# Reordering the routing of the last token groups: an earlier second table, ranks moved by one product, scatters in a row

**Profile.** The page is one execution under the profiler, slowest core; times in us unless marked ns, Lnnn a source line. Parts: engine busy times, 40 slices in busy tenths (PEclk is TensorE's granted clock), DMA queues, the critical chain, the costliest instruction groups (busy, mean ns, idle before and its releaser), DMA issues.

```text
span 227.9 us, 5993 instructions
## 1 busy us (share of the span) xinstructions
PE 201.5 (88%) x1698; PEld 158.7 (70%) x1698; DVE 154.2 (68%) x561; ACT 146.2 (64%) x379; POOL 126.6 (56%) x160
## 2 busy tenths in 40 slices
PE   7989999999999999999889779959699797799950
PEld 2678888888765555455328679849689697789850
DVE  1477777787667999999997776556266355354663
ACT  3487788888667687777654668647356447456551
POOL 8425241523794217766728645855646485765585
PEclk9999999999999999999999979999979999979997
DMA  3999999999990001101176647736756565474010
GB/s 107 211 366 414 411 412 408 410 409 402 267 231 1 0 6 36 36 33 41 42 226 177 170 123 193 197 109 167 205 138 152 150 203 158 139 179 106 23 38 6
DMA packets 28416, 40.45 MB, mean 177 GB/s; under 512 B 3497, under 2 KB 18126, under 8 KB 28384
## 3 DMA queue, kind: packets, MB, share of 16 engines
q1 hardware_dynamic: 26112, 35.80, 50.0%
q0 software_dynamic: 2272, 4.27, 5.5%
HBM read 17.95 MB, written 22.56 MB: 178 GB/s over the span
## 4 chain that ended last, share of the span: by engine, by line
PE 74%; ACT 7%; issue 5%; another core or an unknown queue 4%; DVE 4%; DMA 2%; POOL 2%; ACTq 1%; SPq 0%; DVEq 0%
PE pair L312 18%; PE pair L807 16%; PE pair L820 9%; PE bank L654 6%; ACT qfeat L983 3%; PE bank L820 3%; PE bank L734 3%; PE pair L757 3%; PE pair L734 3%; PE pair L800 2%; PE pair L699 2%; POOL out_dram L562 2%; PE pair L624 2%; PE bank L634 2%
## 5 line engine op out<-in xcount | busy, mean ns | idle before, releaser
L983 ACT ACTIVATE qfeat<-pair,w_sb 128x128 f32<-128x128 f32 x156 | 44.8, 371 | 28.5 <-PE pair L807 14.8
L807 PE MATMUL pair<-xsT,w_slot 128*128 128x128 f32 x312 | 44.4, 288 | 3.4 <-ACT xsT L973 1.9
L807 PEld LDWEIGHTS pair<-xsT,w_slot 128*128 128x128 f32 x312 | 40.0, 201 | 5.5 <-issue 3.3
L543 POOL DMA_INDIRECT sorted_rows<-x,dest x32 | 32.3, 1010 | 19.3 <-DVE dest L1211 7.6
L820 PE MATMUL pair<-w_sb,qfeat 128*128 x232 | 33.7, 292 | 3.0 <-ACT qfeat L983 2.5
L312 PE MATMUL pair<-wkv_part,xT_all 128*128 128x256 f32 x192 | 33.6, 320 | 1.1 <-ACT vals L906 0.8
L571 POOL TENSOR_TENSOR ksum<-kfeat 128x512 f32<-128x512 f32 x12 | 16.6, 1379 | 30.7 <-DVE kfeat L1071 30.7
L820 PEld LDWEIGHTS pair<-w_sb,qfeat 128*128 128x128 f32 x232 | 30.8, 206 | 3.8 <-issue 3.8
L562 POOL DMA_INDIRECT out_dram<-x_all x26 | 26.2, 1009 | 11.5 <-DVE x_all L1332 5.8
L312 PEld LDWEIGHTS pair<-wkv_part,xT_all 128*128 128x128 f32 x192 | 28.3, 188 | 4.4 <-issue 4.3
L312 PE MATMUL pair<-xT_all,wq_part 128*128 128x512 f32 x72 | 24.3, 456 | 0.0
(11 more groups left out here) (195 smaller groups left out, 399.2 us busy)
## 6 DMA issues: line engine op xcount, KB each, us to landing
sorted_rows<-pad_rows SPq DMA_DIRECT2D x11, 1584.0 KB, 22.0
w_slot<-in_L_ffn_w_dram SPq DMA_DIRECT2D x39, 256.0 KB
x_all<-in_L_attn_x_dram SPq DMA_DIRECT2D x8, 256.0 KB, 5.4
w_sb<-in_L_ffn_w_dram SPq DMA_DIRECT2D x4, 512.0 KB, 13.8
x_all<-sorted_rows SPq DMA_DIRECT2D x26, 66.0 KB
xs<-sorted_rows SPq DMA_DIRECT2D x13, 66.0 KB
w_sb<-in_L_ffn_b_dram SPq DMA_DIRECT2D x1, 512.0 KB, 7.0
sorted_rows<-x,dest POOLq DMA_INDIRECT x32
```

What stands on the lines that cost most here:

```text
L543: g_.indirect_dma_start(out=sorted_rows, out_offset=bass.IndirectOffsetOnAxis(ap=dest[:, ring, i:i + 1], axis=0), in_=x1[:, ring, i, :], i ...
L807: last = mm(h_bank[t % 2][:, k * P:(k + 1) * P], w1_slot[:, t % WB, k * P:(k + 1) * P], xsT[:, t % 2, :], start=True, stop=True)
L983: a_.activation(hT[:, t % 2, k * P:(k + 1) * P], h_bank[t % 2][:, k * P:(k + 1) * P], ACT.Gelu, bias=w2_sb[:, bass.ds(w_at[t] + (FF + D + ...
```

**Timings so far.**

- time, median of 3 runs: 230.0 us (228.34 to 231.41)
- the profiled execution: 229.74 us, its span 227.9 us
- busy: PE, PEld, DVE, ACT, POOL: 88%, 70%, 68%, 64%, 56% of the span
- chain that ended last: PE 74%, ACT 7%, issue 5%, DVE 4%, another core or an unknown queue 4%
- DMA: 40.45 MB, mean 177 GB/s

**Computes.**

```python
x = L0_attn_x                                             # (4, 1024, 128)
# attention
q_proj = elu1(einsum('bhnd,hdf->bhnf', q, proj_matrix))
k_proj = elu1(einsum('bhnd,hdf->bhnf', k, proj_matrix))
kv = einsum('bhnf,bhnd->bhfd', k_proj, v)
attn = einsum('bhnf,bhfd->bhnd', q_proj, kv)
z = 1.0 / (einsum('bhnf,bhf->bhn', q_proj, k_proj.sum(axis=2)) + 1e-08)
x = layernorm(x + (attn * z[..., None]) @ w_out + b_out)
# experts
expert_id = argmax(einsum('bsh,he->bse', x, wr) + br, axis=-1)
h = gelu(einsum('bsh,ehf->ebsf', x, w1) + b1)             # F = 512, E = 8
y = einsum('ebsf,efh->ebsh', h, w2) + b2
x = layernorm(x + y[expert_id])
```

**Modification.** On SP, the load of the fourth tile's weights comes behind the loads of the first three tiles' rows, and rows 3 to 5 alternate with weights 3 to 5; the row loads wait for one table step less (TAB_A - 1, by which `row_tab` is written). On DVE the steps that end the first table and the row numbers of group 4 come ahead of `newton_second(6)`, and the second table is built right behind the row numbers of group 5 and mixed with the sums and statistics of group 7, while the scores of group 6 follow later. On PE the ranks of group 5 come ahead of `down(0)` and not behind it, and the ranks of group 6 come behind `down(3)` and not behind `down(2)`. On ACT three of the four rows of group 5 are normalised ahead of `gelu(1)`, and one behind it. On POOL the last three scatters of group 7 follow each other, with one store ahead of them and the rest behind.

```diff
--- before.py
+++ after.py
@@ -410,7 +410,7 @@
 
             def load_rows(t):
                 reach(sp, xs_turned, t - XS + 1)
-                at = offset(sp, ENG.SP, row_tab, t, E * CAP - P)
+                at = offset(sp, ENG.SP, row_tab, t, E * CAP - P, TAB_A - 1)
                 sp.dma_start(row_slot(t), sorted_rows[bass.ds(at, P), :]).then_inc(xs_loaded[t % XS], 16)
 
             def load_weights(t):
@@ -419,15 +419,16 @@
                 sp.dma_start(w1_slot[:, t % WB, :], w1_pieces[bass.ds(at, FF), :].rearrange("(p c) d -> p (c d)", c=FC)
                              ).then_inc(w1_loaded[t % WB], 16)
 
-            for t in range(4):
+            for t in range(3):
                 load_weights(t)
             for i in range(XR):
                 sp.wait_ge(scattered[i], 16 * GT * len(range(i, GA, XR)))
-            for t in range(4):
+            for t in range(3):
                 load_rows(t)
-            for t in range(4, WB):
+            for t in range(3, WB):
                 load_weights(t)
-            for t in range(4, NA):
+                load_rows(t)
+            for t in range(WB, NA):
                 load_rows(t)
             for t in range(WB, NA + 2):
                 load_weights(t)
@@ -592,8 +593,10 @@
             token_numbers(G - 1)
             scatter(G - 2, range(GT))
             inverse_deviations(0)
-            for t in range(GT):
-                scatter(G - 1, (t,))
+            scatter(G - 1, (0,))
+            store(0)
+            scatter(G - 1, (1, 2, 3))
+            for t in range(1, GT):
                 store(t)
             for t in range(GT, NT):
                 if t in POWER_BEFORE:
@@ -847,8 +850,8 @@
             turn(2)
             weights_of(2)
             project(G - 1)
+            ranks(G - 3)
             down(0)
-            ranks(G - 3)
             up(2)
             turn(3)
             weights_of(3)
@@ -857,12 +860,13 @@
             turn(4)
             weights_of(4)
             down(2)
-            ranks(G - 2)
             for s in range(3, 7):
                 up(s + 1)
                 turn(s + 2)
                 weights_of(s + 2)
                 down(s)
+                if s == 3:
+                    ranks(G - 2)
             ranks(G - 1)
             for s in range(7, NT):
                 tile_step(s)
@@ -997,10 +1001,10 @@
             keep_rows(1)
             gelu(0)
             keep_rows(2)
-            layer_norm(G - 3, (0, 1))
+            layer_norm(G - 3, (0, 1, 2))
             gelu(1)
+            layer_norm(G - 3, (3,))
             keep_rows(3)
-            layer_norm(G - 3, (2, 3))
             gelu(2)
             keep_rows(4)
             gelu(3)
@@ -1387,19 +1391,20 @@
             tab().tensor_scalar(jump[:, :], first_tiles[:, 0:E - 1], -float(P), float(CAP), ALU.mult, ALU.add).then_inc(tab_step, 1)
             newton_first(6)
             jumps_of(first, NA)
+            row_numbers(4)
+            sum_jumps(first)
             q_features(7, 3)
-            sum_jumps(first)
-            row_numbers(4)
-            newton_second(6)
             tab().scalar_tensor_tensor(row_tab[:, first], tile_no[:, first], float(P), t_jump[:, first], ALU.mult, ALU.add
                                        ).then_inc(tab_step, 1)
+            assert done[0] == TAB_A - 1
             next_rows(4)
+            pick_rows(4)
+            newton_second(6)
             offsets_of(first)
             assert done[0] == TAB_A
+            rows(4)
             normalise(6)
-            pick_rows(4)
             statistics(5, 0)
-            rows(4)
             statistics(5, 1)
             statistics(5, 2)
             statistics(5, 3)
@@ -1428,59 +1433,59 @@
                 moments(6, i)
             add_epsilon(6)
             weights_of(0)
+
+            row_numbers(5)
             add_bias(0)
-            weights_of(1)
-
-            row_numbers(5)
-            add_bias(1)
             next_rows(5)
             pick_rows(5)
-            shift_of(6)
+            weights_of(1)
             rows(5)
             used_rows(region)
-            scale_scores(6)
+            add_bias(1)
             used_tiles()
             tiles_as_floats()
+            tab().tensor_tensor(left[:, :], tiles_f[:, :], first_tiles[:, :], ALU.subtract).then_inc(tab_step, 1)
+            tab().tensor_tensor_scan(second_end[:, 1:E + 1], ones_e[:, :], left[:, :], float(NA), ALU.mult, ALU.add).then_inc(tab_step, 1)
+            tab().tensor_scalar(second_end[:, :], second_end[:, :], float(NB), None, ALU.min).then_inc(tab_step, 1)
+            add_x(7)
+            ends_passed(second_end, second, NB - NA)
+            add_x_score(7)
+            tab().tensor_tensor(second_tiles[:, :], second_end[:, 1:E + 1], second_end[:, 0:E], ALU.subtract).then_inc(tab_step, 1)
+            statistics(7, 0)
+            tab().tensor_tensor(both_tiles[:, :], first_tiles[:, :], second_tiles[:, :], ALU.add).then_inc(tab_step, 1)
+            shift_of(6)
+            scale_scores(6)
+            tab().tensor_tensor(kept[:, :], both_tiles[:, 0:E - 1], first_tiles[:, 1:E], ALU.subtract).then_inc(tab_step, 1)
+            statistics(7, 1)
+            tab().tensor_scalar(jump[:, :], kept[:, :], -float(P), float(CAP), ALU.mult, ALU.add).then_inc(tab_step, 1)
             bias_scores(6)
-            tab().tensor_tensor(left[:, :], tiles_f[:, :], first_tiles[:, :], ALU.subtract).then_inc(tab_step, 1)
-            add_x(7)
+            jumps_of(second, NB - NA)
+            statistics(7, 2)
+            sum_jumps(second)
             best_score(6)
-            add_x_score(7)
-            tab().tensor_tensor_scan(second_end[:, 1:E + 1], ones_e[:, :], left[:, :], float(NA), ALU.mult, ALU.add).then_inc(tab_step, 1)
-            statistics(7, 0)
-            tab().tensor_scalar(second_end[:, :], second_end[:, :], float(NB), None, ALU.min).then_inc(tab_step, 1)
+            tab().tensor_scalar(base[:, :], first_tiles[:, 0:1], -float(NA), float(P), ALU.add, ALU.mult).then_inc(tab_step, 1)
+            statistics(7, 3)
+            tab().scalar_tensor_tensor(t_row[:, second], tile_no[:, second], float(P), t_jump[:, second], ALU.mult, ALU.add
+                                       ).then_inc(tab_step, 1)
             is_best(6)
-            statistics(7, 1)
-            ends_passed(second_end, second, NB - NA)
+            tab().tensor_scalar(row_tab[:, second], t_row[:, second], base[:, :], None, ALU.add).then_inc(tab_step, 1)
+            moments(7, 0)
+            experts_of(second)
             count_best(6)
-            statistics(7, 2)
-            tab().tensor_tensor(second_tiles[:, :], second_end[:, 1:E + 1], second_end[:, 0:E], ALU.subtract).then_inc(tab_step, 1)
+            first_weights_of(second)
+            moments(7, 1)
+            offsets_of(second)
+            assert done[0] == TAB_B
             choose(6)
-            statistics(7, 3)
-            tab().tensor_tensor(both_tiles[:, :], first_tiles[:, :], second_tiles[:, :], ALU.add).then_inc(tab_step, 1)
-            moments(7, 0)
-            moments(7, 1)
-            tab().tensor_tensor(kept[:, :], both_tiles[:, 0:E - 1], first_tiles[:, 1:E], ALU.subtract).then_inc(tab_step, 1)
             moments(7, 2)
             moments(7, 3)
-            tab().tensor_scalar(jump[:, :], kept[:, :], -float(P), float(CAP), ALU.mult, ALU.add).then_inc(tab_step, 1)
             add_row(0)
             add_epsilon(7)
-            jumps_of(second, NB - NA)
             row_statistics(0)
-            sum_jumps(second)
-            tab().tensor_scalar(base[:, :], first_tiles[:, 0:1], -float(NA), float(P), ALU.add, ALU.mult).then_inc(tab_step, 1)
             row_moments(0)
-            tab().scalar_tensor_tensor(t_row[:, second], tile_no[:, second], float(P), t_jump[:, second], ALU.mult, ALU.add
-                                       ).then_inc(tab_step, 1)
             add_row(1)
-            tab().tensor_scalar(row_tab[:, second], t_row[:, second], base[:, :], None, ALU.add).then_inc(tab_step, 1)
             row_statistics(1)
-            experts_of(second)
             row_moments(1)
-            first_weights_of(second)
-            offsets_of(second)
-            assert done[0] == TAB_B
 
             row_numbers(6)
             weights_of(2)
```

**Forecast.** From 117 us on, PE was taken to set the expert tiles at some 1.9 us each, interrupted by waits. Tables 0, ranks and rows with scatters about -0.5 us: 229.5 us, range 226.8 to 232.0.

**Outcome.** The kernel now needs 0.95% more time.

The changed kernel takes 231.18 us (median of 26 runs, 229.26 to 232.91) against 229.88 us (226.94 to 232.28) before. The ratio is 1.0095, 95% interval 1.007 to 1.012: slower by about 1%, within 2%. Ratios in this document leave out runs that were clearly slower than their kernel's fastest, so they can differ from the quotient of the two medians, which is 1.006 here. On another chip the same kernel came to 231.18 against 229.72 us, ratio 1.0065 (1.002 to 1.011). So it is slower by 0.6 to 1.0%, some 1.3 to 2.2 us.

What follows compares the result with a forecast made beforehand.

Steps and rivals of the forecast that it cites:

- First table: Earlier `row_tab` starts first row loads about 0.7 us sooner; PE's project of group 6 comes some 0.3 us later; sum 0 us.
- Second table: Ends some 3 us sooner, but PE turned the first tile needing it with 2.8 us of slack already, so 0 us.
- Ranks of group 5 and one more normalised row ahead of the first products: Now ahead of `down(0)` and `gelu(1)`: +0.5 us, mostly hidden by ACT's following wait of 3.11 us.
- ACT then waits 3.11 us for something without a record: ACT's wait after these ranks and rows, taken to depend on neither table and to hide most of the +0.5 us.
- Group 6's scatters delayed by about 1 us: On POOL: ranks of group 6 come a tile later and delay that group's scatters by about 1 us.
- Scatters of group 7 in a row: On POOL: the last waited for ACT's row, not stores; gain nothing, or 0.5 us if the third part's rows start sooner.
- The strongest way to a slower time: Late group 6 scatters push the third part's rows behind PE's need, one more unrecorded 3 us wait falls on the chain: 233.5 us.

**Why the prediction was wrong.**

The prediction was 229.5 us, about 0.5 us faster, with no change clear of noise. Measured were 231.18 us and a ratio of 1.0095 (1.007 to 1.012); the time lies in the stated range, the sign was wrong. The sum itself leaned one way: its terms were 0, 0, a cost of up to 0.5 us and a gain of 0 to 0.5 us, and -0.5 us is their most favourable end.

The main cause of the measured outcome: the change lets POOL's four indirect scatters of group 6 go out in a row, and while they do, PE's signals are held up; the one that tile 8 is turned was raised 2.8 us late, and ACT idled 2.7 us for it. In the profile the changed kernel is 2.3 us ahead of the one before at tile 7 and 0.6 us behind at tile 8. Holding the third and fourth of these scatters back on POOL, with nothing else touched, took the ratio to before from 1.0065 to 1.0095 (two timings) down to 0.9936 (0.989 to 0.998). Putting the ranks of group 6 back where they were, which also set these scatters apart, took it to 1.0015 (0.998 to 1.005). That the row isn't the whole of it is said further down.

Step by step:

- First table, 0 us expected. The first row load went out at 115.42 us against 117.16, of which 0.7 us is the offset of the two profiles, and PE's wait of 0.22 us for rows went. Right in kind; the 1.0 us that is left compares with 0.7 us forecast.
- Second table 3 us sooner, worth 0 us. It ended 2.8 us sooner (130.79 against 133.55 us) and its first row load went out 3.0 us sooner (133.50 against 136.51 us), each with the same 0.7 us of offset in it. The slack of 2.8 us was read rightly.
- Ranks of group 5 and one more normalised row ahead of the first products, +0.5 us, mostly hidden. The row given for these ranks, 0.24 us, is that of the ranks of group 6; group 5's take 0.24 us too. The copy of tile 4 came 0.7 us sooner, not later (counted from the last exponential).
- "ACT then waits 3.11 us for something without a record, which I take to depend on neither table." This is the step that failed, and with it the zero for closing up the scatters below. The wait was taken as a fixture to hide things behind. It ended 1.8 us behind the start of the last of four scatters in a row, and when in the kernel before two of those scatters were held back, it fell from 3.13 to 0.33 us and the kernel took 228.34 us against 229.72 us (ratio 0.9938, 0.990 to 0.998). A wait that POOL's order sets is one that a change of POOL's order can make again.
- Group 6's scatters delayed by about 1 us, worth nothing. Counted from the last exponential, the first went out 0.4 us later and the last 1.7 us sooner (as recorded, 134.95 against 135.27 us and 138.89 against 141.29 us). They were closed up, and that is what cost. The prediction asked when the scatters end, and not what else goes on while they are issued.
- Scatters of group 7 in a row gain nothing, or 0.5 us. In the kernel before, this part alone gave 1.0006 (0.996 to 1.005), as expected of the nothing and not of the gain; stores are indirect DMAs too, and the old order was itself a row of six, from 143.98 to 150.91 us. Within the whole change it seems not to be free: with POOL's old order put back there the ratio was 1.001 (0.997 to 1.005).
- The strongest way to a slower time was said to be late row loads and one more unrecorded wait of 3 us. One more unrecorded wait of 2.7 us did come, though not from late rows of the third part: it fell at tile 8, which is of the first part.

What stays open is how the loss is shared out. Three different edits, each undoing one thing in the changed kernel, brought the ratio from 1.0065 or 1.0095 to about 1.00: POOL's old order at group 7 (1.001), the row of group 7 broken (1.000), the ranks put back (1.0015). Only the third and fourth scatter of group 6 held back took it clearly below 1 (0.9936). In the profile with POOL's old order the wait of 2.57 us at tile 8 was still there, so it and the loss of 1% aren't the same number. Nor do the profiles follow the medians: with the ranks put back the wait at tile 8 was gone, and yet the profiled execution took 230.35 us, against 230.34 us for the changed kernel's. Each wait shifts the phase of what follows, the next row of scatters or stores and where the clock falls: behind the wait that ended at 149.64 us, PE's granted clock was at its level of 1.2 GHz and eight products took 2.04 us in place of 0.89. One profile for each kernel can't share this out. Also open is why the signals are late: that rows of indirect DMAs make them so is shown by holding scatters back, what the two share is not.

**What to carry to other kernels.**

A wait that the profile puts down to nothing has a cause all the same: before hiding work behind it or calling it fixed, look at what every other engine does in it, in several places, and for a constant distance (here 1.7 to 1.95 us behind the start of the last of a row of indirect DMAs). Look at when the semaphore was raised, too, where the trace keeps it. Work that an idle engine does closer together is not free for that: where POOL scatters while PE and ACT hand tiles to each other, try indirect DMAs in ones or twos instead of fours, for instance by letting each wait for the tile that is being worked on, and time it, since a row that is broken in one place can form in another (six in a row, and waits of 4.01 and 1.73 us, after one such edit). And when a routing step is moved, check what it stood in step with; here the old place of the ranks kept the scatters apart without anyone having asked it to.

**What the runs showed of the hardware.**

- A scatter or store of 128 rows takes POOL 0.95 to 1.1 us as recorded, and in a row they start 1.25 to 1.4 us apart. The Trainium skill says in "Perfetto Trace Analysis", section "DMA Instruction — SWDGE (GPSIMD)", that the recorded end of such an instruction is when the last descriptor is written and not when the data has moved. The trace agrees: in the kernel before the last scatter of group 5 ends at 131.12 us in its record, and the last of the group's completion signals came at 134.12 us.
- While they go out in a row, signals of PE are held up and then raised together. In the changed kernel five of them, for work that ended from 137.02 to 139.02 us, were raised from 140.70 to 140.98 us, the order of the work kept, and ACT and DVE went on at once. In the first 85 us of the two traces, in which POOL issues no indirect DMA, no recorded signal of PE was more than 0.3 us late (some 140 in each). From then to the last stores, every one that was over 0.5 us late, in the traces of all the kernels, was raised within 2.5 us of the start of an indirect DMA.
- ACT mostly goes on 1.7 to 1.95 us behind the start of the last of a row of three or more (seven places in the two traces; up to 2.4 us in the experiments), but also in the midst of a row (0.94 us behind the fourth of six in the kernel before). The hold can begin ahead of the third start: tile 7 in the changed kernel, turned by 136.12 us, was copied at 136.16 us, but the products that ended at 137.02 us, ahead of the third start at 137.62 us, were signalled at 140.70 us. Two in a row cost less and not always: the copy of tile 6 in the kernel before, behind scatters at 135.27 and 136.69 us, began at 137.34 us, 0.3 us behind its transpose (136.80 to 137.07 us); in the changed kernel with the third scatter held back, behind scatters at 137.26 and 138.68 us, the signal of tile 7's transpose was 1.3 us late.
- It isn't PE's signals alone. In the changed kernel's wait that ended at 130.53 us DVE idled 0.87 us for a result of its own that had ended at 129.44 us; that signal was raised at 130.41 us, just ahead of two late ones of PE at 130.48 and 130.51 us.

```profile
130.43 0.16 DVE L1301 TENSOR_SCALAR e_tab<-t_expert 1x8 int32<-1x8 f32 x1 [0.87 <-DVE t_expert L1291]
```

- The waits bring a second cost at times. PE sat idle from 147.6 to 150.05 us in the changed kernel, the granted clock was 0.57 from 150 to 154 us, and eight products took 2.04 us. Behind the wait that ended at 130.53 us the clock stayed at full (1.00 from 131 to 138 us), so this cost comes at some waits and not at others. Whether it makes up part of the spread of 226.9 to 232.3 us that the unchanged kernel shows is not shown.
